# Seven more products of a step stream 112 token columns in place of 128

**Profiler page.** The page is one execution under the profiler, slowest core; times in us unless marked ns, Lnnn a source line. Parts: engine busy times, 40 slices in busy tenths (PEclk is TensorE's granted clock), DMA queues, the critical chain, the costliest instruction groups (busy, mean ns, idle before and its releaser), DMA issues.

```text
span 630.4 us, 14248 instructions
## 1 busy us (share of the span) xinstructions
PE 572.9 (91%) x5177; PEld 433.8 (69%) x5178; DVE 359.4 (57%) x1066; ACT 312.2 (50%) x635; POOL 213.0 (34%) x436
## 2 busy tenths in 40 slices
PE   8787889999999999999999999898777899999984
PEld 7564646657566566675766657557556889999974
DVE  3426456576675668766758767465434564444423
ACT  2233354655645656565475655654312256666603
POOL 2102313323133231323333333434254454344333
PEclk9978799999999999999999999997978999999998
DMA  8999010647759467155272454340501011111132
GB/s 289 297 380 283 18 50 20 236 126 262 253 157 347 150 236 249 45 212 169 89 256 57 200 180 175 110 177 33 209 26 34 24 50 46 47 50 43 37 123 87
DMA packets 25987, 91.95 MB, mean 146 GB/s; under 512 B 3356, under 2 KB 14492, under 8 KB 21580
## 3 DMA queue, kind: packets, MB, share of 16 engines
q1 hardware_dynamic: 23788, 86.78, 40.8%
q0 software_dynamic: 2144, 4.41, 2.1%
HBM read 77.47 MB, written 13.70 MB: 145 GB/s over the span
## 4 chain that ended last, share of the span: by engine, by line
PE 72%; DVE 13%; ACT 7%; issue 3%; POOL 2%; DMA 1%; POOLq 0%; SPq 0%; DVEq 0%; ACTq 0%
PE ps L549 14%; PE ps L534 12%; PE ps L809 10%; PE ps L542 7%; PE ps L816 5%; PE ps L558 3%; PE ps L686 2%; PE ps L779 2%; PE ps L762 2%; PE ps L520 2%; ACT PT L860 2%; PE ps L619 2%; ACT c_qk L882 1%; DVE P L1186 1%; PE ps L722 1%
## 5 line engine op out<-in xcount | busy, mean ns | idle before, releaser
L549 PE MATMUL ps<-big,PT 125*64 125x128 f32 x1536 | 102.8, 287 | 4.6 <-ACT w_d_qT L856 3.0
L420 POOL TENSOR_SCALAR vare<-mv 128x1 f32<-128x1 f32 x96 | 21.3, 222 | 249.2 <-DVE mv L1008 249.2
L549 PEld LDWEIGHTS ps<-big,PT 125*64 125x64 f32 x1536 | 88.9, 144 | 19.4 <-issue 15.8
L860 ACT ACTIVATE PT<-ps 125x512 f32<-125x512 f32 x80 | 46.1, 596 | 58.2 <-PE ps L542 58.2
L809 PE MATMUL ps<-big 128*128 128x128 f32 x560 | 68.6, 276 | 0.8 <-DVE big L1279 0.8
L809 PEld LDWEIGHTS ps<-big 128*128 128x128 f32 x560 | 65.3, 192 | 1.0 <-DVE big L1279 1.0
L542 PE MATMUL ps<-first_in,P 128*125 128x128 f32 x384 | 60.8, 297 | 4.6 <-ACT PT L860 1.9
L542 PEld LDWEIGHTS ps<-first_in,P 128*125 128x125 f32 x384 | 49.0, 195 | 12.5 <-ACT PT L860 8.2
L422 POOL TENSOR_TENSOR rstd<-vare,minus_half 128x1 f32<-128x1 f32 x96 | 54.5, 568 | 8.0
L975 ACT ACTIVATE big<-big 128x512 f32 x70 | 40.1, 621 | 33.2 <-PE ps L809 32.5
L534 PE MATMUL ps<-big,w_b_xT 128*64 128x500 f32 x192 | 50.6, 607 | 0.0
(11 more groups left out here) (196 smaller groups left out, 1024.0 us busy)
## 6 DMA issues: line engine op xcount, KB each, us to landing
big<-in_ctx_rows SPq DMA_DIRECT2D x16, 1536.0 KB, 11.0
big<-in_ctx_T SPq DMA_DIRECT2D x16, 1500.0 KB, 9.3
mbc<-mask_scaled SPq DMA_DIRECT2D x32, 375.0 KB, 5.7
routed<-zeros SPq DMA_DIRECT2D x4, 1935.0 KB, 16.8
big<-in_moe_T SPq DMA_DIRECT2D x2, 3072.0 KB, 10.6
big<-routed SPq DMA_DIRECT2D x35, 64.5 KB, 1.8
xT<-in_x_T SPq DMA_DIRECT2D x16, 112.0 KB, 3.8
big<-expert_out SPq DMA_DIRECT2D x2, 512.0 KB, 5.5
```

What stands on the lines that cost most here:

```text
L549: m = nc.tensor.matmul(ps[HALF * b:HALF * (b + 1), 7, 0:128], PT[n][0:SP, c, HALF * b:HALF * (b + 1)], nat[i % U][0:SP, SC * b + c, :], st ...
L860: nc.scalar.activation(PT[n][0:SP, 4 * third:4 * third + 4, :].rearrange("p c t -> p (c t)"), ps[0:SP, bank, :], ACT.Identity).then_inc(s_ ...
```

**Starting point.**

| what | value |
|---|---|
| time before, median of 3 runs | 633.82 us (633.55 to 635.37) |
| the profiled execution's own time | 632.62 us |
| its span in the profile | 630.4 us |
| TensorE busy with products (PE) | 572.9 us, 91% of the span |
| VectorE (DVE) / ScalarE (ACT) / GpSimd (POOL) busy | 57% / 50% / 34% |
| mean granted TensorE clock | 0.967 of full speed |
| chain that ended last | PE 72%, DVE 13%, ACT 7%, issue 3% |

**Reference program.**

```python
def _L1_attn_ref(x, ...):
    def _mlp(x, W1, b1, W2, b2):
        h = jax.nn.gelu(x @ W1 + b1, approximate=False)
        return h @ W2 + b2
    q = _mlp(x, W1q, b1q, W2q, b2q)
    k = _mlp(x, W1k, b1k, W2k, b2k)
    v = _mlp(x, W1v, b1v, W2v, b2v)
    scores = jnp.einsum('bid,bjd->bij', q, k) / scale * mask
    out = jnp.einsum('bij,bjd->bid', scores, v)
    ...
def _L1_xattn_ref(q_in, k_v, Wq, bq, Wk, bk, Wv, bv):
    q = q_in @ Wq + bq
    k = k_v @ Wk + bk
    v = k_v @ Wv + bv
    sim = jnp.einsum('bid,bjd->bij', q, k) * SCALE
    attn = jax.nn.softmax(sim, axis=-1)
    return jnp.einsum('bij,bjd->bid', attn, v)
...
x = _layernorm(x + _L1_attn_ref(x, ...), axis=-1)
x = _layernorm(x + _L1_xattn_ref(x, ctx_1024, ...), axis=-1)
```

**Change tried.**

`by_batch` gives the view of the 56 tokens of each block of 64 places; it now takes any number of blocks. Seven products whose streamed operand is a row of token places read and write through it: two with w2, three with w1, and the two with xwq and xwk. The ScalarE instructions that carry their results to SBUF do so as well. The places between the tokens are set to zero once, by VectorE at the start, for five tiles; before, GpSimd set one tile (a_qT) to zero as a whole.

```diff
         def by_batch(v):
-            return v.rearrange("p (b n) -> p b n", b=2)[:, :, 0:N]
+            return v.rearrange("p (b n) -> p b n", n=HALF)[:, :, 0:N]
...
-            nc.gpsimd.memset(W["a_qT"], 0.0).then_inc(padded, 1)
...
                     for n in range(2):
-                        nc.tensor.matmul(ps[:, 6, 128 * n:128 * (n + 1)], w2[:, n, :], c_h[:, n, :], start=True, stop=True)
+                        nc.tensor.matmul(by_batch(ps[:, 6, 128 * n:128 * (n + 1)]), w2[:, n, :], by_batch(c_h[:, n, :]), start=True, stop=True)
...
-                    nc.tensor.matmul(ps[:, 6, 128:256], xwq, W["d_xT"], start=True, stop=True).then_inc(pd_qm, 1)
+                    nc.tensor.matmul(by_batch(ps[:, 6, 128:256]), xwq, by_batch(W["d_xT"]), start=True, stop=True).then_inc(pd_qm, 1)
...
-                    nc.tensor.matmul(ps[:, 7, 384:512], xwk, W["d_q1"], start=True, stop=True)
+                    nc.tensor.matmul(by_batch(ps[:, 7, 384:512]), xwk, by_batch(W["d_q1"]), start=True, stop=True)
...
                     for n in range(3):
-                        m = nc.tensor.matmul(ps[:, 6, 128 * (n + 1):128 * (n + 2)], w1[:, n, :], W["c_xT"], start=True, stop=True)
+                        m = nc.tensor.matmul(by_batch(ps[:, 6, 128 * (n + 1):128 * (n + 2)]), w1[:, n, :], by_batch(W["c_xT"]), start=True, stop=True)
...
-                        ins = nc.scalar.activation(c_qk[:, n, :], ps[:, 6, 128 * n:128 * (n + 1)], ACT.Identity, bias=cols[:, bias:bias + 1])
+                        ins = nc.scalar.activation(by_batch(c_qk[:, n, :]), by_batch(ps[:, 6, 128 * n:128 * (n + 1)]), ACT.Identity, bias=cols[:, bias:bias + 1])
...
-                    copy(W["d_q1"], ps[:, 6, 128:256], sd_q1, bias=cols[:, XBQ:XBQ + 1])
+                    copy(by_batch(W["d_q1"]), by_batch(ps[:, 6, 128:256]), sd_q1, bias=cols[:, XBQ:XBQ + 1])
...
-                    copy(W["d_qT"], ps[:, 7, 384:512], sd_qT)
+                    copy(by_batch(W["d_qT"]), by_batch(ps[:, 7, 384:512]), sd_qT)
...
-                        ins = nc.scalar.activation(c_h[:, n, :], ps[:, 6, 128 * (n + 1):128 * (n + 2)], ACT.Gelu, bias=cols[:, bias:bias + 1])
+                        ins = nc.scalar.activation(by_batch(c_h[:, n, :]), by_batch(ps[:, 6, 128 * (n + 1):128 * (n + 2)]), ACT.Gelu, bias=cols[:, bias:bias + 1])
...
             nc.vector.memset(before[:, QT, :], 0.0).then_inc(RS["dv"], RN)
+            for v in [W[n] for n in "a_qT d_q1 d_qT".split()] + [
+                    v[:].rearrange("p n c -> p (n c)") for v in (c_h, c_qk)]:
+                last = nc.vector.memset(v.rearrange("p (b n) -> p b n", n=HALF)[:, :, N:HALF], 0.0)
+            last.then_inc(padded, 1)
```

**Estimate beforehand.** TensorE, busy 91% of the span, was taken to set the pace in steady steps; 0.14 us of products plus 0.06 us of writes a step, over 16 tiles 3.2 us, cut to 2.1 us, gave 631.7 us, range 630.2 to 633.4 us.

**Effect.** New time over old: 0.9954, so close to no change.

The changed kernel took 630.43 us, median of 8 runs (627.64 to 631.74), against 633.58 us (632.61 to 635.37) for 8 runs of the kernel before: a ratio of 0.9954, 95% interval 0.9935 to 0.9972. The profiled execution of the changed kernel took 627.64 us, its span is 625.6 us.

A forecast was written before the change was run, and what follows sets the result against it.

The forecast's parts named there:

- 20 ns a product, seven products make 0.14 us of a step: TensorE's w2, w1, xwq and xwk products: 16 fewer columns save 20 ns each, 0.14 us a step, read from a 112-column product.
- ScalarE's three shorter writes on the way, 0.06 us a step: Two c_qk writes and the d_qT write, where TensorE waits next: 20 ns less each, 0.06 us a step.
- 0.20 us a step and 3.2 us at most, with a third off: Products plus writes over 16 tiles; about a third off for end steps and waits ending elsewhere, above all at VectorE: 2.1 us.
- Zeros for nothing: VectorE sets the zeros once while the first loads are under way; nothing was counted for them.
- two runs of 56 tokens with a gap at no extra cost: ScalarE's two-run a_qT write took 0.35 us against 0.37 us for 128-column d_q1, so no visible cost of two runs.
- The way to the slower side that was feared: Strided reading and writing costs 20 ns more on 14 instructions a step: 4.5 us, 638.3 us; slower by over 0.3%: chance 0.08.

**Why the prediction was right and where it was wrong.**

The forecast was 631.7 us, 2.1 us less than before; measured were 630.43 us, 3.15 us less. The direction and the size fit, but most of the time came from a place that the sum didn't have: that the forecast came so near is luck.

**The main cause is the granted clock, not the shorter streams.** TensorE falls to half its clock several times between 38 and 92 us, and for how long differs from execution to execution. From the transposition of a_o for tile 1 to that for tile 4, which covers this stretch, two kernels took 71.40 us with 112 columns and 71.50 us with 128 at the same mean clock of 0.93, and one with 112 columns took 74.50 us at 0.89. With 39 dummy products in the idle stretches there, and nothing of the change, the kernel before went from 632.87 to 627.74 us, with the clock full from 36 to 92 us; the changed kernel with the same dummy products took 626.74 us. So of a lead of 3 us, some 1.0 us is left once that stretch runs at full clock in both, and the six runs of each don't tell it from nothing. In the first pair of traces 3.8 of 4.8 us of the difference lie there too. Why the changed kernel's runs were granted more clock (none of its 14 runs at a mean of 0.968 or less, 47 of 69 before) stays open. With the change in the first six steps alone the kernel took 632.20 us, with it in the later steps alone 631.99 us, both nearer to the 633.11 us of before than to the changed kernel. With the later steps alone, and with ScalarE's shorter writes alone, 5 of 12 runs each had a mean clock of 0.974 or more, against 4 of 69 before; so parts of the change seem to shift the odds, and how is not shown.

**"20 ns a product, seven products make 0.14 us of a step": wrong.** This is the step that failed. The 20 ns were read from one product of two passes that stands by itself, in rows rounded to 10 ns, and were multiplied by seven; the single records give 374 against 387 ns, 13 ns. But the weight loads set the pace within a group of products: they start 109 to 112 ns apart, and passes behind them 112 ns apart, with 128, 112 and, in a run with half the columns, 56. Only the first pass of a group gives its time back, 13 ns, and there are four groups (the products with w2, w1, xwq and xwk): 0.05 us, of which 0.03 us arrived. The w2 group's share is lost at once, as the product behind it waits for its own weight load. Halving the columns again took 0.07 us off a step where columns as the pace would have taken 0.65 us. The kernel before already showed it: its routing logits stream 8 columns and need 0.96 us for eight passes.

**ScalarE's three shorter writes on the way, 0.06 us a step: nearly right.** Each got 12 to 14 ns shorter, not 20. With them alone and 128-column products a step fell from 25.85 to 25.81 us, by 0.04 us.

**0.20 us a step and 3.2 us at most, with a third off: too much.** The step fell by 0.065 us, and the eleven steps from tile 4 to tile 15 together by 0.35 to 0.48 us. They gave back 0.17 us in one step, from tile 9 to tile 10, which took 26.56 us in place of 26.39 us. That one step was as long (26.59 us) where only the first six steps had the change, so it is not the columns. All seven traces in which VectorE sets the zeros have it at 26.5 to 26.6 us, and the three in which GpSimd does have 26.39 us; why is not shown.

**Zeros for nothing, two runs of 56 tokens with a gap at no extra cost: right, but for that one step.** The first a_o transposition comes at 17.43 us, before at 17.44 us, and none of the products and ScalarE writes that now go in two runs got longer. The way to the slower side that was feared, 20 ns more on each of 14 instructions a step, did not come.

**The clock was left out.** The page of before had it in view, with digits of 7 and 8 between 30 and 80 us, and the forecast used the mean of a kernel that is not granted the same clock twice.

**What to carry to other kernels.**

A shorter stream is worth little where weight loads pace the passes (13 ns for a group of up to six passes here): before multiplying a saving by the number of products, look at how far apart the loads start within a group, and for a group with far fewer columns that takes as long. Where the clock row of the page shows dips, compare the same stretch of the program in two executions of the same kernel before a difference of 1% or less is put down to a change, and price the dips by themselves: here filling the idle stretches of two steps was worth more than the change, 5.1 us against 3.15 us.

**What the runs showed of the hardware that was not expected.**

The same kernel is granted a different clock from one execution to the next: from the transposition of a_o for tile 1 to that for tile 4 the changed kernel needed 69.94 us in one execution and 71.40 us in another, though from tile 0 to tile 1 it took 11.42 and 11.41 us, and 69 runs of the kernel before reach from 628.73 to 634.49 us. The Trainium skill (page "TensorE: Matmul & The Clock Gate", section "What's actually happening") says that what watches the engine's activity runs freely and does not start anew with a kernel. The traces fit that: of two traces in which TensorE was equally busy (4.92 us) from 61.1 to 67.5 us, one was back at full clock by 68 us and the other not before 70 us.

Idle stretches of a few tenths up to 1.9 us, spread over 36 to 88 us, come with a lower clock, which slows the work between them: dummy products in them, which nothing waits for, raised the mean clock on the way from tile 1 to tile 4 from 0.89 to 1.00 and shortened it from 74.72 to 68.06 us.
